# The node stage spread over more turns, and the x3 of all nodes moved beside a gather of rows

## What was changed

The node stage no longer computes or stores x3. Its steps are put into other turns: a chunk is loaded 12 turns ahead instead of 8 and its last store comes 3 turns behind instead of 1. Many buffers are twice as deep, for which the space of x3's is used too, and the loop is unrolled eight times instead of four. The shift `nb4` (minus mean times reciprocal deviation), before two instructions of GpSimd, is one of VectorE. The five uses of the four PSUM banks come in another order.

A new function `all_x3` reads x2 of all nodes back in 49 chunks of 1024 nodes, adds the bias, normalises and stores x3. It runs on SyncE, VectorE and ScalarE in the same block as GpSimd's gather of rows of layer 1, which is now written as `gather_rows`. Of the diff the loads and stores of SyncE that only change their depth, and ScalarE's reordered copies, are left out; of TensorE's and VectorE's turns only the new order is shown.

```diff
-    U = 4
+    U = 8
...
-    AHEAD_N, BEHIND_N = 8, 1
+    AHEAD_N, BEHIND_N = 12, 3
...
-                store("x3", X3, 2, g.x3_dram, "x3", t.at(-1))
...
-            def shifts(t):
...
-                shifts(t)
-                scatter(t, 0)
                 c = t.at(0)
                 if c is not None:
-                    after(pool, "x2", c)
-                    freed(pool, "x3", c, 2)
-                    stored(pool, "x3", c, 2)
-                    POOL.tensor_tensor(X3[c.slot(2)], X2[c.slot(2)], spread(g.gat_bias[2]), ALU.add).then_inc(s("x3p"), 1)
-                c = t.at(1)
-                if c is not None:
-                    v = VV[c.slot(4)]
+                    v = VV[c.slot(8)]
                     after(pool, "vn", c)
                     POOL.tensor_tensor(v, v, spread(g.gamma), ALU.mult).then_inc(s("vg"), 1)
                     after(pool, "vg", c)
                     POOL.tensor_tensor(v, v, spread(g.beta), ALU.add).then_inc(s("vb"), 1)
+                scatter(t, 0)
                 scatter(t, 1)
...
+                c = t.at(10)
                 if c is not None:
+                    pe.wait_ge(s(f"load{c.slot(8)}"), c.round(8, 16) + 16)
+                    reached(pe, "z1T", t.at(8))
+                    transposes(bank(t, XTP), X[c.slot(8)]).then_inc(s("xTp"), 1)
+                c = t.at(9)
                 if c is not None:
                     after(pe, "xT", c)
+                    reached(pe, "x1T", t.at(4))
+                    if t.at(4) is None:
+                        reached(pe, "y", t.at(6))
                     A.matmul(flat(bank(t, Z1TP)), g.root1[:], flat(XT[c.slot(2)]), start=True, stop=True).then_inc(s("z1Tp"), 1)
+                c = t.at(4)
                 if c is not None:
                     after(pe, "x1T", c)
                     freed(pe, "v", c, 2)
                         A.matmul(L[:, j, :], g.ones3[:], g.gate_parts[:], start=True, stop=False)
                         ins = A.matmul(L[:, j, :], X1T[c.slot(2)][:, j, :], g.A_gate[:], start=False, stop=True)
                     ins.then_inc(s("Lp"), 1)
+                c = t.at(5)
+                if c is not None:
+                    after(pe, "x1", c)
+                    reached(pe, "y", t.at(7))
+                    if t.at(7) is None:
+                        reached(pe, "z1", t.at(6))
+                    transposes(bank(t, X1TP), Y[c.slot(8)]).then_inc(s("x1Tp"), 1)
+                c = t.at(8)
+                if c is not None:
+                    after(pe, "z1T", c)
+                    reached(pe, "z1", t.at(7))
+                    out = bank(t, Z2)
+                    for j in range(G4):
+                        A.matmul(out[:, j, :], g.ones3[:], g.b2_parts[:], start=True, stop=False)
+                        ins = A.matmul(out[:, j, :], Z1T[c.slot(2)][:, j, :], g.root2[:], start=False, stop=True)
+                    ins.then_inc(s("z2p"), 1)
+                    reached(pe, "xT", t.at(10))
+                    transposes(bank(t, Z1P), Z1T[c.slot(2)]).then_inc(s("z1p"), 1)
...
                 w = stats_turn(t, -1)
                 if w is not None:
                     after_turn(act, "stats", w)
+                    reached(act, "x1", t.at(4))
+                    reached(act, "vn", t.at(-1))
+                    if stats_turn(t, -2) is not None:
+                        after_turn(act, "rs", stats_turn(t, -2))
                     ACTE.activation(g.ln4[:], g.st4[w.slot(2)][:, :, 2], ACT.Ln, bias=g.eps[:, 0:1], scale=1.0 / D).then_inc(s("ln"), 1)
                     after_turn(act, "ln", w)
                     if stats_turn(t, -3) is not None:
                         after_turn(act, "nb", stats_turn(t, -3))
                     ACTE.activation(g.rs4[w.slot(2)], g.ln4[:], ACT.Exp, scale=-0.5).then_inc(s("rs"), 1)
...
             def turn(t):
+                c = t.at(7)
                 if c is not None:
                     after(dve, "z2p", c)
+                    z2 = g.bank4[(5 * (t.e - 1) + Z2) % 4]
+                    V.scalar_tensor_tensor(M[c.slot(4)], z2, 0.0, X[c.slot(8)], ALU.max, ALU.add).then_inc(s("y"), 1)
                 c = t.at(2)
                 if c is not None:
                     after(dve, "g", c)
+                    V.tensor_tensor(G[c.slot(4)], G[c.slot(4)], gate_view(c)[:, :, 0:D], ALU.mult).then_inc(s("v"), 1)
+                c = t.at(-1)
+                if c is not None:
+                    v = VV[c.slot(8)]
+                    after(dve, "vb", c)
+                    V.scalar_tensor_tensor(v, v, 0.0, Y[c.slot(8)], ALU.max, ALU.add).then_inc(s("w"), 1)
+                c = t.at(2)
+                if c is not None:
+                    after(dve, "v", c)
+                    freed(dve, "x2", c, 8)
+                    V.tensor_tensor(VV[c.slot(8)], G[c.slot(4)], Y[c.slot(8)], ALU.add).then_inc(s("v2"), 1)
                 if stats_turn(t, -2) is not None and stats_turn(t, 0) is not None:
                     after_turn(dve, "nb", stats_turn(t, -2))
                 taken = None
+                c = t.at(7)
                 if c is not None:
                     after(dve, "y", c)
+                    taken = stats(t, TA, M[c.slot(4)])
+                c = t.at(-1)
                 if c is not None:
+                    after(dve, "w", c)
+                    taken = stats(t, TC, VV[c.slot(8)])
                 c = t.at(2)
                 if c is not None:
                     after(dve, "v2", c)
+                    taken = stats(t, TB, VV[c.slot(8)])
+                if taken is not None:
+                    taken.then_inc(s("stats"), 1)
+                w = stats_turn(t, -1)
+                if w is not None:
+                    after_turn(dve, "rs", w)
+                    reached(dve, "x2", t.at(-4))
+                    V.scalar_tensor_tensor(g.nb4[w.slot(2)], g.st4[w.slot(2)][:, 8:12, 1], -1.0, g.rs4[w.slot(2)][:, 8:12],
+                                           ALU.mult, ALU.mult).then_inc(s("nb"), 1)
+                c = t.at(6)
+                if c is not None:
+                    stored(dve, "x1", c, 8)
+                    freed(dve, "w", c, 8)
+                    freed(dve, "x1Tp", c, 8)
+                    for j in range(G4):
+                        ins = V.tensor_scalar(Y[c.slot(8)][:, j, :], M[c.slot(4)][:, j, :], mean(w, TA, j), rstd(w, TA, j),
+                                              ALU.subtract, ALU.mult)
+                    ins.then_inc(s("x1"), 1)
                 c = t.at(1)
                 if c is not None:
+                    v = VV[c.slot(8)]
+                    for j in range(G4):
+                        ins = V.tensor_scalar(v[:, j, :], v[:, j, :], mean(w, TB, j), rstd(w, TB, j), ALU.subtract, ALU.mult)
+                    ins.then_inc(s("vn"), 1)
...
+def all_x3(g, s, block):
+    nc = g.nc
+    V, ACTE = nc.vector, nc.scalar
+    J = 8
+    n = -(-N // (J * P))
+    run = lambda eng, turn: node_turns(eng, n, 3, 1, turn)
+    X, X3, ST, LN, RS, NB = g.dX, g.dX3, g.dst, g.dln, g.drs, g.dnb
...
+    @block.sync
+    def _(sp):
+        def turn(t):
+            c = t.at(3)
+            if c is not None:
+                freed(sp, "x3p", c, 4)
+                sp.sem_inc(s("turn_sp"), 1)
+                sp.dma_start(X[c.slot(4)], rows(g.x2_dram, c)).then_inc(s(f"load{c.slot(4)}"), 16)
+            c = t.at(-1)
+            if c is not None:
+                after(sp, "x3", c)
+                sp.sem_inc(s("turn_sp"), 1)
+                if c.last:
+                    last = Turns(0, n - 2, n - 2, n)
+                    sp.wait_ge(s(f"store{last.slot(4)}"), 16 * ((n - 2) // 4 + 1))
+                sp.dma_start(rows(g.x3_dram, c), X3[c.slot(4)]).then_inc(s(f"store{c.slot(4)}"), 16)
+        run(sp, turn)
+        for h in range(4):
+            sp.wait_ge(s(f"store{h}"), 16 * ((n + 3 - h) // 4))
...
+        def turn(t):
+            c = t.at(0)
+            if c is not None:
+                after(dve, "rs", c)
+                freed(dve, "x3", c, 4)
+                dve.sem_inc(s("turn_dve"), 1)
+                V.scalar_tensor_tensor(NB[c.slot(4)], ST[c.slot(4)][:, :, 1], -1.0, RS[c.slot(4)], ALU.mult, ALU.mult).then_inc(s("nb"), 1)
+            c = t.at(2)
+            if c is not None:
+                dve.wait_ge(s(f"load{c.slot(4)}"), c.round(4, 16) + 16)
+                freed(dve, "x3", c, 4)
+                if c.since(4):
+                    dve.wait_ge(s(f"store{c.slot(4)}"), c.round(4, 16))
+                dve.sem_inc(s("turn_dve"), 1)
+                V.tensor_tensor(X3[c.slot(4)], X[c.slot(4)], g.gat_bias[2][:, None, :].to_broadcast([P, J, D]), ALU.add).then_inc(s("x3p"), 1)
+                after(dve, "x3p", c)
+                freed(dve, "nb", c, 4)
+                for i in range(0, J, 2):
+                    ins = V.bn_stats(ST[c.slot(4)][:, i:i + 2, :].rearrange("p a b -> p (a b)"),
+                                     X3[c.slot(4)][:, i:i + 2, :].rearrange("p j f -> p f j"))
```

(170 more changed lines are left out.)

98 lines of the change are left out of this document (14 added, 84 removed).

## The program it belongs to

```python
x = _layernorm(x + _L0_gnn_ref(x, ...))   # RGCN, two convolutions: z = relu(sum_r mean_r W_r + z root + b)
x = _layernorm(x + _L1_gnn_ref(x, ...))   # gated mean of the neighbours, with a layer norm and relu of its own
x = _layernorm(x + _L2_gnn_ref(x, ...))   # three attention layers; out = segment_sum(...) + b
x = _layernorm(x + _L3_gnn_ref(x, ...))   # attention grouped by source, elu
```

## Where the time went without the edit

| what | value |
|---|---|
| median of 3 runs | 7278.56 us (7266.9 to 7295.38) |
| time of the profiled execution | 7285.64 us |
| span of the profiled execution | 7283.8 us |
| busy over the span: PE, DVE, ACT, POOL | 54%, 62%, 27%, 50% |
| moved by DMA | 546.06 MB, mean 75 GB/s |

### Its profile

The page is one execution under the profiler, slowest core; times in us unless marked ns, Lnnn a source line. Parts: engine busy times, 40 slices in busy tenths (PEclk is TensorE's granted clock), DMA queues, the critical chain, the costliest instruction groups (busy, mean ns, idle before and its releaser), DMA issues. The chain is left out here.

```text
span 7283.8 us, 86711 instructions
## 1 busy us (share of the span) xinstructions
PE 3966.4 (54%) x14186; PEld 2453.9 (34%) x14186; DVE 4530.0 (62%) x15559; ACT 1991.0 (27%) x5060; POOL 3606.7 (50%) x3944
## 2 busy tenths in 40 slices
PE   2888886777877785078874120040044643333555
PEld 1555453333533353055543120030033532222444
DVE  5777776997379986278834831850875134444566
ACT  1777774111111111045521110020012210000577
POOL 0777776776643302722265145227256756666222
PEclk9888997998589955578855675575555555555555
DMA  4333332111410033222211032023034112222455
GB/s 186 122 123 123 123 123 79 26 26 52 136 60 25 23 123 107 52 66 69 68 50 31 27 76 43 3 86 54 2 132 138 53 34 32 32 32 32 130 153 147
DMA packets 319466, 546.06 MB, mean 75 GB/s; under 512 B 71167, under 2 KB 102575, under 8 KB 319370
## 3 DMA queue, kind: packets, MB, share of 16 engines
q1 hardware_dynamic: 215882, 404.56, 16.7%
q0 software_dynamic: 103488, 140.52, 10.0%
HBM read 262.27 MB, written 285.30 MB: 75 GB/s over the span
## 5 line engine op out<-in xcount | busy, mean ns | idle before, releaser
L1636 DVE SCALAR_TENSOR_TENSOR work<-psL,w_ring,work 128x128 f32<-128x128 f32 x2352 | 702.3, 342 | 0.0
L1547 POOL DMA_INDIRECT sums_all<-gat_dram,src_slot_i x392 | 370.8, 946 | 588.4 <-PEq L1531 469.5
L1606 ACT ACTIVATE work<-psT 128x128 f32<-128x128 f32 x784 | 214.9, 277 | 1335.3 <-PE psT L1565 1335.3
L1578 PE MATMUL psL<-Wrel,work 128*128 128x512 f32 x784 | 431.6, 632 | 209.3 <-DVE work L1636 192.5
L947 DVE SCALAR_TENSOR_TENSOR work<-carry,in_first,sums_all 128x128 f32<-128x128 f32 x1176 | 430.8, 428 | 73.6 <-PE psT L702 53.6
L810 ACT ACTIVATE work<-psT 128x512 f32<-128x512 f32 x343 | 203.9, 595 | 902.2 <-PE psT L702 901.9
L1917 POOL DMA_INDIRECT U_dram<-work,add_row x196 | 311.3, 1588 | 230.7 <-DMA U_dram<-work,add_row 187.1
L1565 PE MATMUL psT<-ident,work 128*128 128x128 f32 x784 | 289.8, 375 | 221.0 <-DMA work<-x_dram,src_i 110.5
L1579 PE MATMUL psL<-Wrel,work 128*128 128x512 f32 x784 | 401.8, 594 | 0.0
L1840 DVE SCALAR_TENSOR_TENSOR sums_all<-sums_all,same_ring (+1 forms) x1176 | 378.6, 382 | 21.4 <-DVE same_ring L1830 10.0
L1935 PE MATMUL psT<-work,ones 128*128 128x128 f32 x392 | 155.7, 501 | 408.7 <-DVE work L1974 408.7
(11 more groups left out here) (354 smaller groups left out, 11786.5 us busy)
## 6 DMA issues: line engine op xcount, KB each, us to landing
x_dram<-sums_all SPq DMA_DIRECT2D x294, 256.0 KB, 2.1
work<-x_dram SPq DMA_DIRECT2D x245, 256.0 KB, 2.8
gat_dram<-RW SPq DMA_DIRECT2D x147, 264.0 KB, 2.0
U_dram<-sums_all SPq DMA_DIRECT2D x1, 25872.0 KB
sums_all<-U_dram SPq DMA_DIRECT2D x98, 264.0 KB
sums_all<-in_x SPq DMA_DIRECT2D x98, 256.0 KB, 3.0
z_dram<-sums_all SPq DMA_DIRECT2D x98, 256.0 KB, 3.0
x_dram<-work SPq DMA_DIRECT2D x98, 256.0 KB, 2.6
```

The costliest lines, as they stand in the source:

```text
L1547: nc.gpsimd.indirect_dma_start(to, None, table, row_index).then_inc(s(f"row{j}"), 16)
L1578: A.matmul(out[:, 0:512], g.T2[j % 2], g.Wrel[layer][:, 0:512], start=True, stop=True)
L1636: ins = V.scalar_tensor_tensor(out, p, w, out, ALU.mult, ALU.add)
```

## Forecast, written ahead of the run

The prediction took TensorE to bound the node stage at 9.0 us a chunk. Its terms, -160 + 20 (fill and drain) + 20 (longer gather stage) = -120 us, gave 7,155 us, range 7,085 to 7,225.

## Measured

New time over old: 0.9723, so faster.

The changed kernel takes 7080.06 us (median of 4 runs, 7069.68 to 7091.41) against 7282.68 us before (4 runs): a ratio of 0.9723, 95% interval 0.9698 to 0.9749. That is 202.6 us less, where 120 us less had been forecast.

A forecast was written before the change was run, and what follows sets the result against it.

The forecast's parts named there:

- 120 us less had been forecast: Whole kernel: the sum of -160 us and +20 us in the node stage and +20 us in the gather stage.
- Both terms: Node stage: 160 us less, some 20 us given back by filling and draining; gather stage of layer 1: 20 us longer.
- a ring: Node stage: statistics, logarithm, exponential, norm and transpose go round once a turn; VectorE waits 2.2 us a chunk, TensorE 1.5.
- 98 x 1.65 = 160 us less: Node stage: with TensorE as the bound, a chunk falls from 10.67 to 9.0 us, 160 us less over 98 chunks.
- The 9.06 us of busy time: Node stage before: TensorE's busy time a chunk, from 169.8 of 200 us; a turn should come nearly down to it.
- Six more turns of filling and draining: Node stage: the new order's longer start and end give back some 20 us of the gain, an estimate.
- 210 of 244 us fits, narrowly: Gather stage of layer 1: 88 us of DMA time for the gather plus 122 us for x3's transfers fit in 244.
- 20 us for a longer stage: Gather stage of layer 1: allowance of 20 us for computing x3 of all nodes beside the gather.
- the 140 forecast for it, fill included: Node stage, net gain: 160 us less from the shorter turn, with some 20 us given back by filling and draining.

## Looking back

### Why the prediction was too small

The direction was right, and the place: the kernel gains in the node stage and pays in the gather stage. Both terms were mis-sized, in opposite ways.

**The main cause of the measured gain is the new order of the node stage. With x3 gone from it too, a chunk's time falls from 10.67 to 7.8 us and the stage ends 270.1 us earlier; 195.0 us of that come with the order alone. The moved x3 does not pay for itself in the stages that it touches.** The order alone, with x3's work left in the node stage, brought the turn to 8.6 us and the stage 195.0 us forward, and the whole kernel to 0.9843 of the time before. The moving of x3 alone, in the old order, left the turn at 10.7 us and made the kernel 1.4% slower. On top of the new order it gives 75.1 us in the node stage, where VectorE is then the limit and loses a quarter of its statistics, and takes 98.9 us in the gather of the rows: 24 us more than it gives, where the same node stage took 966.0 to 977.2 us in three kernels. Which part of the new order pays (the distances between the turns, the deeper buffers, the order of the banks, the longer unrolled loop) was not separated. The change is still 76 us faster than the order alone, by the two medians, because in the kernel with x3 left in the node stage an unchanged stage, that of convolution 1, took 84 us longer, with VectorE standing still for 63.0 us at the returns of its loop.

Point by point:

- *"So statistics, logarithm, exponential, norm and transpose go round once a turn, and no engine is full."* Half right. The turn is a ring that the new order opens, and no engine was full, but what set its length was not VectorE's statistics. Taking x3's quarter of them out of the old order left the turn as it was, 10.0 us where the clock stays at 1.00 and 10.7 in the mean, and only lengthened the wait, from 2.2 to 3.4 us. In the timeline before, the statistics were done 1.0 us before their logarithm began, because the three passes of the gate stood in front of it on ScalarE, waiting for TensorE's gate products: a wait of 163.9 us in 73 turns, as long as VectorE's, which the prediction did not use. With those passes put behind the deviations, and nothing else changed, the wait fell to 0.7 us and the turn to 10.1 us; 1.1 us of a new wait, for GpSimd's addition of beta, then stood in the turn.
- *"With TensorE as the bound I expect 9.0 us a chunk: 98 x 1.65 = 160 us less."* The step that failed: the busy time of TensorE, taken as the floor of a turn, was mis-sized. TensorE does become full (597 of 600 us, and VectorE with 591 beside it), but at 7.8 us. The 9.06 us of busy time were taken over from a stretch in which TensorE stopped once a turn and was granted a clock of 0.90 in the mean; without the stops the clock is 1.00, and the same twelve transposes keep it busy for 1.7 us in place of 2.3. Even with the stops, a turn of the kernel before that ran at 1.00 throughout held only 8.3 us of busy time, and one with a mean clock of 0.75 held 10.9 us; what takes it from 8.3 to 7.8 us stays open. A difference of 10.67 - 7.8 = 2.9 us over 98 chunks is 281 us, 121 more than the term.
- *"Six more turns of filling and draining give back some 20 us, an estimate."* Of the right size: 281 us less in the steady part against 270.1 us in the stage leave some 11 us.
- *"210 of 244 us fits, narrowly; I allow 20 us for a longer stage."* This term failed too. From the gather's first transfer to the next stage it took 354.6 us in place of 256.0, and the stretch up to the end of the next rows gather grew by 90.4 us. The prediction added the DMA engine time of the two, 88 us for the gather and 122 us for reading x2 and storing x3, as if each kept beside the other what it takes alone. But the gather's packets held the DMA engines for 159 us instead of 89, and the big transfers took 82 us of them for 28.8 MB, by which their 51.2 MB want 145 us, an estimate: 304 us together, more than the 245 that there were. The DMA share stood at 0.98, and the pass waited for its transfers: 9.4 us a chunk (245 us for the 26 chunks whose 262 instructions ScalarE ran beside the gather) in place of 4.4 alone. With the loads of x2 left out, half of the bytes, all of the pass fell inside the gather; put behind the gather, with its loads, it took 214 us. So the shared DMA engines are the cause, not VectorE, ScalarE or GpSimd. Why a packet of the gather holds them longer beside big transfers stays open.

The two errors hid each other in part: the node stage gave 130 us more than the 140 forecast for it, fill included, and the gather took 70 us more than the 20. The rest of the 81 us between 120 forecast and 201 in the two spans, about 20 us, lies in stages that the change does not touch. (From the median of 7278.6 us the forecast's sum gives 7158.6 us; it was put down as 7,155.)

### What to carry to other kernels

A busy time read from a stretch in which the engine stops each turn is not the floor for the same work without stops: look for a turn at the granted clock that the faster kernel will have, and read the busy time there. When a turn is a ring, look at what an in-order engine was doing when its input was ready, since a wait is put down to the last step of the ring and not to the work that stood in front of it; and expect a second ring behind the first. Two streams of transfers do not add up by the engine time that each takes alone, so a pass put "beside" a gather should be costed with the gather's packets slowed as well.

### What was not expected of the hardware

A stage that nobody changed took 84 us longer in the kernel with the new order and x3 kept in the node stage: its gather of convolution 1 took 555 us to issue in place of 492. Windows of the kernel after, of that one, and of three pieces inside it:

```profile
966.00:1458.00 492.00, 386.70 (x932) 153.48 (x932) 474.24 (x1874) 50.58 (x188) 373.13 (x391) 0.99 0.10 26
```

```profile
1041.00:1596.00 555.00, 397.54 (x903) 159.07 (x904) 461.93 (x1815) 49.12 (x182) 370.51 (x390) 0.91 0.09 24
...
1226.00:1236.40 10.40, 8.60 (x23) 3.43 (x21) 9.98 (x40) 1.11 (x4) 7.79 (x8) 1.00 0.10 25
...
1256.00:1260.00 4.00, 0.84 (x3) 0.14 (x1) 0.00 (x0) 0.28 (x1) 3.09 (x4) 1.00 0.13 37
...
1260.00:1266.80 6.80, 2.83 (x4) 1.31 (x5) 5.16 (x20) 0.00 (x0) 2.09 (x3) 0.50 0.04 11
```

VectorE, which that stage needs most, is full in the first piece. In the second it does nothing at all, and TensorE runs out of work, while the clock is still at 1.00. Only then does the clock fall, to 0.50 in the third. So the lower mean clock, 0.91 in place of 0.99, follows the stops and is not where they begin. VectorE's wait at the first instruction of each round of that stage's loop, and what the queue that loads instructions moved in the stage (packets, MB, share of 16 engines), in the kernel with x3 kept:

```profile
DVE w_ring L1757 <- issue: 63.0, 11, 6.0
```

```profile
q14 instruction: 62, 0.51, 0.3%
```

and in the kernel after:

```profile
DVE w_ring L1737 <- DVE sums_all L1715: 4.2, 13, 0.4
```

```profile
q14 instruction: 8, 0.07, 0.0%
```

In 11 rounds VectorE stood still for nearly 6 us before that instruction, waiting for no other engine that the profile shows, and the stage loaded 62 packets of instructions in place of 8. The stops and the loads come together. That the loads cause the stops, and why this kernel alone has them, was not tested.
